# Mixture of experts after a graph layer: the experts' second product turned round, two tiles behind the first, with four buffers

### What does this kernel compute?

```python
def ffn(x, Wr, W1s, b1s, W2s, b2s, W1p, b1p, W2p, b2p):   # D=128, F=512, E=8, K=2
    shared = gelu(x @ W1s + b1s) @ W2s + b2s
    rw = softmax(x @ Wr); topw, topi = top_k(rw, K)
    topw = topw / sum(topw)
    mask = sum(one_hot(topi, E) * topw[..., None], axis=-2)
    h = gelu(einsum('bsd,edf->bsef', x, W1p) + b1p)
    priv = einsum('bsef,efd->bsed', h, W2p) + b2p
    return shared + einsum('bsed,bse->bsd', priv, mask)
x = x + gnn(layernorm(x), adj, ...)
x = x + ffn(layernorm(x), ...)
```

### Which lines change?

The tiles are 71 where they were 72. The second product takes the activations as weights, in blocks of 128 rows, and the expert's second matrix as the moving side, so the result comes out with rows on partitions: 24 matmuls of 128 columns, where there were 12 of 256. The bias comes from one matmul of 256 columns ahead of them, from a table of bias rows for all experts, 590 KB in DRAM, that one load brings in at the start in place of two small ones. The turning back and ScalarE's copy of the result are gone; VectorE scales straight out of PSUM. ScalarE makes one high part and VectorE one low part a tile, of 128x1024. The second product runs two tiles behind the first, with four buffers for the hidden values and their parts. TensorE reads four experts' numbers at a time, and the loops go four tiles a turn. The lines that are taken out of the engines' bodies are in the listing above.

```diff
-RTILES = TOP * TOKENS // RB + E
+RTILES = TOP * TOKENS // RB + E - 1
+TTILES = RTILES // 4 * 4 + 4
...
-        b2_rows = sb("b2_rows", [P, D], F16)
+        b2_rows = sb("b2_rows", [P, E + 1, D], F16)
...
+        hid4 = (axT[:, 0:FC, 0:RB], axT[:, 0:FC, RB:2 * RB],
+                xnT[:, :, :].rearrange("p c n -> p (c n)").rearrange("p (f n) -> p f n", f=FC),
+                diag[:, :, :, :].rearrange("p c t n -> p (c t n)").rearrange("p (f n) -> p f n", f=FC))
+        parts4 = [buf[:, :, :, :].rearrange("p w f n -> p (w f n)").rearrange("p (b w f n) -> p b w f n", b=2, w=2, f=FC)[:, b, :, :, :]
+                  for buf in parts for b in range(2)]
...
+        def tiles(engine, body, first, after):
+            for i in range(first, 4):
+                body(i, i % 4, i)
+            with engine.Fori(4, RTILES // 4 * 4 - 3, 4) as t:
+                for j in range(4):
+                    body(t + j, j, None)
+            for i in range(RTILES // 4 * 4, RTILES + after):
+                body(i, i % 4, i)
...
-            sp.dma_start(b2_in[:, :], b2).then_inc(s_const, 16)
-            sp.dma_start(b2_f[:, :], b2s).then_inc(s_const, 16)
+            sp.dma_start(b2_f, b2).then_inc(s_const, 16)
...
+            def gelus(t, j, i, q):
+                if q == 0 and (i is None or i >= 4):
+                    act.wait_ge(s_down, t - 3)
+                act.wait_ge(s_up, 2 * t + q + 1)
+                for f in (2 * q, 2 * q + 1):
+                    last = nc.scalar.activation(hid4[j][:, f, :], bank[:, 2 * (j % 2) + q, RB * (f % 2):RB * (f % 2 + 1)],
                                                 ACT.Gelu, bias=bias_t[:, f, bass.ds(t, 1)], scale=UNSCALE)
...
+                last.then_inc(s_hid, 1)
+            def high(t, j):
+                act.wait_ge(s_hid, 2 * (t + 1))
+                nc.scalar.activation(parts4[j][:, 0, :, :], hid4[j], ACT.Copy, scale=HS).then_inc(s_high, 1)
+            def body(t, j, i):
+                if has(i, 0, RTILES):
+                    gelus(t, j, i, 0)
                 if has(i, -1, RTILES):
...
+                    high(t - 1, (j - 1) % 4)
+                if has(i, 0, RTILES):
+                    gelus(t, j, i, 1)
             act.wait_ge(s_sh_down, 2 * HALF)
...
+            tiles(act, body, 0, 1)
...
+                flat = b2_rows[:, :, :].rearrange("p e d -> p (e d)")
+                V.tensor_scalar(flat, b2_f, BS, None, ALU.mult).then_inc(s_b2, 1)
                 dve.wait_ge(s_b2, 1)
...
+                low = slice(LOW_ROW, 2 * LOW_ROW)
+                V.scalar_tensor_tensor(flat[low, :], b2_f[low, :], BS, flat[low, :], ALU.mult, ALU.subtract).then_inc(s_b2, 1)
...
+            def rows_in(t, j, i):
+                c = j % 2
+                dve.wait_ge(s_xt[c], 16 * (t // 2 + 1) if i is not None else 8 * t + 8 * (2 - c))
+                V.tensor_copy(xtail[:, bass.ds(t, 1), :, :].rearrange("p a h w -> p (a h) w"), xt[:, c, :, D:RW]).then_inc(s_xtail, 1)
+                dve.wait_ge(s_xtT_ps, t + 1)
+                V.tensor_scalar(xth[:, c, :], bank[:, 6 + c, 0:RB], XS, None, ALU.mult).then_inc(s_xth, 1)
+                dve.wait_ge(s_xth, t + 1)
+                V.scalar_tensor_tensor(xtl[:, c, :], bank[:, 6 + c, 0:RB], XS, xth[:, c, :], ALU.mult, ALU.subtract).then_inc(s_xtl, 1)
+            def hidden_low(t, j):
+                dve.wait_ge(s_high, t + 1)
+                V.scalar_tensor_tensor(parts4[j][:, 1, :, :], hid4[j], HS, parts4[j][:, 0, :, :],
+                                       ALU.mult, ALU.subtract).then_inc(s_low, 1)
+            def result(t, j, i):
+                c = j % 2
+                tail = xtail[:, bass.ds(t, 1), :, :].rearrange("p a h w -> p (a h) w")
+                if i is None or i >= 2:
+                    dve.wait_ge(s_ysent[c], 16 * RH * (t // 2) if i is not None else 16 * t - 16 * c)
+                V.tensor_copy(yid[:, c, :], tail[:, :, 0].bitcast(I32))
+                summed = dve.lower_val(t + 1)
+                V.scalar_tensor_tensor(yt[:, c, :, :], bank[:, 4 + c, 0:RH * D].rearrange("p (h d) -> p h d", d=D), UNSCALE2,
+                                       tail[:, :, 1:2].to_broadcast([P, RH, D]), ALU.mult, ALU.mult).then_inc(s_yt, 1)._wait_ge(s_down, summed)
+            def body(t, j, i):
                 if has(i, 1, RTILES):
...
+                    rows_in(t + 1, (j + 1) % 4, None if i is None else i + 1)
+                if has(i, -3, RTILES):
+                    result(t - 3, (j - 3) % 4, None if i is None else i - 3)
+                if has(i, -1, RTILES):
+                    hidden_low(t - 1, (j - 1) % 4)
+            tiles(dve, body, -1, 3)
...
+            def rows_in(t, j, i):
+                c = j % 2
+                pe.wait_ge(s_xt[c], 16 * (t // 2 + 1) if i is not None else 8 * t + 8 * (2 - c))
+                for h in range(RH):
+                    if h == 1 and (i is None or i >= 3):
+                        pe.wait_ge(s_hid, 2 * (t - 2))
+                    last = nc.tensor.transpose(bank[:, 6 + c, h * P:(h + 1) * P], xt[:, c, h, 0:D], ident)
+                last.then_inc(s_xtT_ps, 1)
+            def first_product(t, j, e):
+                c = j % 2
+                rows_split = pe.lower_val(t + 1)
+                for f in range(FC):
+                    ps = bank[:, 2 * c + f // 2, RB * (f % 2):RB * (f % 2 + 1)]
+                    wh, wl = (w[:, bass.ds(e, 1), f, :].rearrange("p a f -> p (a f)") for w in (w1_h, w1_l))
+                    first = MM(ps, wh, xth[:, c, :], start=True, stop=False)
+                    if f == 0:
+                        first._wait_ge(s_xtl, rows_split)
+                    MM(ps, wh, xtl[:, c, :], start=False, stop=False)
+                    last = MM(ps, wl, xth[:, c, :], start=False, stop=True)
+                    if f % 2:
+                        last.then_inc(s_up, 1)
+            def second_product(t, j, i, e):
+                c = j % 2
+                bank_free, low_done = pe.lower_val(t - 1), pe.lower_val(t + 1)
+                bias = MM(bank[:, 4 + c, 0:RH * D], b2_ones[:, :], b2_rows[:, bass.ds(e, 1), :].to_broadcast([P, RH, D]),
+                          start=True, stop=False, skip_group_check=True)
+                if i is None or i >= 2:
+                    bias._wait_ge(s_yt, bank_free)
+                for f in range(FC):
+                    wh, wl = (w[:, bass.ds(e, 1), f, :].rearrange("p a d -> p (a d)") for w in (w2_h, w2_l))
+                    for h in range(RH):
+                        ps = bank[:, 4 + c, h * D:(h + 1) * D]
+                        high, low = (parts4[j][:, w, f, h * P:(h + 1) * P] for w in range(2))
+                        first = MM(ps, high, wh, start=False, stop=False, skip_group_check=True)
+                        if f == 0 and h == 0:
+                            first._wait_ge(s_low, low_done)
+                        MM(ps, high, wl, start=False, stop=False, skip_group_check=True)
+                        last = MM(ps, low, wh, start=False, stop=(f == FC - 1), skip_group_check=True)
+                last.then_inc(s_down, 1)
+            def body(t, j, i, e_up, e_down):
                 if has(i, 1, RTILES):
...
+                    rows_in(t + 1, (j + 1) % 4, None if i is None else i + 1)
+                elif has(i, 0, RTILES):
+                    hold(pe, s_hid, 2 * (t - 1))
                 if has(i, 0, RTILES):
...
+                    first_product(t, j, e_up)
+                if has(i, -2, RTILES):
+                    second_product(t - 2, (j - 2) % 4, None if i is None else i - 2, e_down)
             pe.wait_ge(s_w2l, 3)
             pe.wait_ge(s_table, 1)
...
+            expert_of = [pe.alloc_register(f"expert_of_{j}") for j in range(4)]
+            before = [pe.alloc_register(f"expert_before_{j}") for j in range(2)]
+            def value(register):
+                return pe.snap(register, min_val=0, max_val=E)
+            pe.reg_load(expert_of, etab[0:1, 0:4])
+            e = [value(r) for r in expert_of]
+            for i in range(-1, 4):
+                body(i, i % 4, i, e[i % 4], e[(i - 2) % 4])
+            with pe.Fori(4, RTILES // 4 * 4 - 3, 4) as t:
+                for j in range(2):
+                    pe.reg_mov(before[j], expert_of[2 + j])
+                pe.reg_load(expert_of, etab[0:1, bass.ds(t, 4)])
+                e = [value(r) for r in before + expert_of]
+                for j in range(4):
+                    body(t + j, j, None, e[2 + j], e[j])
+            for j in range(2):
+                pe.reg_mov(before[j], expert_of[2 + j])
+            pe.reg_load(expert_of, etab[0:1, RTILES // 4 * 4:RTILES // 4 * 4 + 4])
+            e = [value(r) for r in before + expert_of]
+            for i in range(RTILES // 4 * 4, RTILES + 2):
+                j = i % 4 if i < RTILES // 4 * 4 + 4 else 4 + i % 4
+                body(i, i % 4, i, e[2 + j] if j < 4 else None, e[j])
```

More of the change, by code:

```diff
@@ L57 @@
 BS = 2.0 ** 6
+LOW_ROW = 32
 TWO_PI = 6.283185307179586
@@ L66 @@
```

(116 more changed lines are left out.)

10 lines of the change are left out of this document (removed).

### What did one profiled run look like?

How to read it: one execution, slowest core, us unless ns; L and a number is a source line. 1 busy time by engine, 2 the same in 40 slices (tenths; PEclk the granted TensorE clock), 3 DMA queues, 4 the chain that set the end, 5 groups by cost and what they waited for, 6 DMA issues and landing times.

```text
span 619.0 us, 17754 instructions
## 1 busy us (share of the span) xinstructions
PE 487.9 (79%) x4413; PEld 365.4 (59%) x4414; DVE 462.2 (75%) x1649; ACT 447.0 (72%) x960; POOL 323.3 (52%) x336
## 2 busy tenths in 40 slices
PE   1476565777766662599879999999999999997994
PEld 0355353555544442267667777777777777784773
DVE  6388888888878885496557777777777777774997
ACT  2385566665555764468569999999999999997882
POOL 4023677777776777683005565556555655565000
PEclk9988868777777775699989999999999999999999
DMA  6611222222223511102112222222222222221887
GB/s 166 169 27 40 73 62 66 68 64 68 70 79 90 145 45 47 37 31 69 36 35 83 74 79 75 79 75 79 75 72 82 73 81 69 84 65 47 284 285 237
DMA packets 60525, 53.92 MB, mean 87 GB/s; under 512 B 15426, under 2 KB 52555, under 8 KB 59476
## 3 DMA queue, kind: packets, MB, share of 16 engines
q1 hardware_dynamic: 51524, 34.57, 20.8%
q0 software_dynamic: 8976, 19.04, 8.7%
HBM read 29.30 MB, written 24.28 MB: 87 GB/s over the span
## 4 chain that ended last, share of the span: by engine, by line
PE 47%; POOL 20%; issue 14%; DVE 8%; DMA 5%; ACT 4%; SPq 1%; DVEq 0%; POOLq 0%; ACTq 0%
POOL expert_rows L456 15%; PE bank L1238 6%; PE bank L1239 5%; PE bank L1240 5%; PE bank L1216 5%; PE bank L1217 5%; PE bank L1218 5%; PE bank L1227 5%; POOL rstd L468 4%; DMA w_f<-w 3%; PE bank L1206 3%; DMA w_f<-expert_results 2%; PE bank L1154 1%; PE bank L1153 1%; PE bank L1152 1%
## 5 line engine op out<-in xcount | busy, mean ns | idle before, releaser
L496 POOL DMA_INDIRECT expert_results<-xn,yid x144 | 142.1, 987 | 142.3 <-DVE xn L1025 119.4
L456 POOL DMA_INDIRECT expert_rows<-rowbuf,pos x128 | 135.4, 1058 | 59.7 <-issue 36.3
L618 ACT ACTIVATE axT<-bank,bias_t 128x256 f32<-128x256 f32 x288 | 119.4, 465 | 19.0 <-PE bank L1218 13.2
L1075 PE MATMUL bank<-axT,xnT 128*64 128x128 f32 (+1 forms) x768 | 69.4, 345 | 26.3 <-ACT axT L532 26.3
L1216 PE MATMUL bank<-xth,w_h 128*128 128x256 f16 x288 | 79.2, 275 | 0.9 <-DVE xtl L1014 0.9
L1217 PE MATMUL bank<-xtl,w_h 128*128 128x256 f16 x288 | 79.3, 275 | 0.0
L1218 PE MATMUL bank<-xth,w_l 128*128 128x256 f16 x288 | 79.2, 275 | 0.0
L518 ACT ACTIVATE rowbuf<-acc,shift,rstd 128x256 f32 (+1 forms) x64 | 33.2, 590 | 63.3 <-DMA expert_rows<-rowbuf,pos 40.7
L1075 PEld LDWEIGHTS bank<-axT,xnT 128*64 128x64 f32 x768 | 55.6, 187 | 38.8 <-ACT axT L532 18.4
L1000 DVE SCALAR_TENSOR_TENSOR is_rel<-axT,is_rel 128x512 f16<-128x512 f32 x72 | 50.0, 694 | 32.1 <-ACT is_rel L626 32.1
L1000 DVE SCALAR_TENSOR_TENSOR hid_parts<-axT,hid_parts 128x512 f16<-128x512 f32 x72 | 49.9, 693 | 27.8 <-ACT hid_parts L626 27.8
(11 more groups left out here) (180 smaller groups left out, 1375.1 us busy)
## 6 DMA issues: line engine op xcount, KB each, us to landing
xt<-expert_rows SPq DMA_DIRECT2D x72, 130.0 KB, 2.3
w_f<-expert_results SPq DMA_DIRECT2D x8, 1024.0 KB, 5.9
acc<-x SPq DMA_DIRECT2D x16, 256.0 KB, 3.1
out<-acc SPq DMA_DIRECT2D x8, 512.0 KB, 3.8
w_f<-w SPq DMA_DIRECT2D x1, 2304.0 KB, 17.0
expert_results<-xn,yid POOLq DMA_INDIRECT x144
adj_sb<-adj SPq DMA_DIRECT2D x16, 128.0 KB, 2.5
expert_rows<-rowbuf,pos POOLq DMA_INDIRECT x128, 2.3
```

The lines of the kernel that those rows point to most:

```text
L456: nc.gpsimd.indirect_dma_start(out=rows_dram[:, :], out_offset=bass.IndirectOffsetOnAxis(ap=pos[:, c, t, j:j + 1], axis=0), in_=rowbuf[:, ...
L496: nc.gpsimd.indirect_dma_start(out=results_dram[:, :], out_offset=bass.IndirectOffsetOnAxis(ap=yid[:, c, h:h + 1], axis=0), in_=yt[:, c, h ...
L618: last = nc.scalar.activation(hid[:, f, RB * c:RB * (c + 1)], bank[:, 2 * c + f // 2, RB * (f % 2):RB * (f % 2 + 1)], ACT.Gelu, bias=bias_ ...
L1075: MM(out_ps, xnT[:, c, n * NODES:(n + 1) * NODES], axT[:, rels[0]:rels[-1] + 1, n * NODES:(n + 1) * NODES], start=(n < 2), stop=False, ski ...
```

### How fast was the old version?

| what | value |
|---|---|
| time, median of three runs | 620.61 us |
| profiled execution, its own time | 620.82 us |
| its span in the profile | 619.0 us |
| TensorE matmuls (PE), busy | 487.9 us, 79% |
| TensorE weight loads (PEld), busy | 365.4 us, 59% |
| VectorE (DVE) busy | 462.2 us, 75% |
| ScalarE (ACT) busy | 447.0 us, 72% |
| GpSimd (POOL) busy | 323.3 us, 52% |
| TensorE's share of the chain that ended last | 47% |

### What was predicted before the run?

TensorE was taken to bound the experts: 72 tiles at 3.42 us becoming 71 at 3.03 us saves 31 us, with 2 us given back at start and drain, making 592 us, range 585 to 604 us.

### Did it help?

New time over old: 0.967, so faster.

The changed kernel takes 600.37 us (median of four runs, 595.29 to 602.18) against 620.86 us; the ratio is 0.967, with a 95% interval of 0.963 to 0.971, so the change makes the kernel 3.3% faster. The four runs lie 7 us apart, where those of before lie 1.6 us apart; why is open.

A forecast was written before the change was run, and what follows sets the result against it.

The forecast's parts named there:

- the price of the turned product: Experts' second product on TensorE: 24 matmuls of 128 columns at 0.056 us each cost 1.34 us; a tile needs 2.98 us.
- The fear that weights addressed by a register might issue at the pace of wide matmuls: Experts' short matmuls on TensorE: at 0.109 us each, a tile takes 4.3 us, about 680 us total; chance of slower 0.05.
- The price of 0.43 us for the turning back: Old expert tile on TensorE: turning back the result takes about 0.43 us more, after a wait for ScalarE's copy.
- ScalarE and VectorE fit beneath TensorE's 3 us a tile: Expert tiles: ScalarE's Gelus about 1.7 and copy 1.06 us, VectorE's difference 1.23 beside about 1.4, both closely under TensorE.
- 0.05 us a tile for reading experts and loop turns: Expert tiles on TensorE: allowance of 0.05 us a tile on top of 2.98, so 3.03 us.
- 2 us for the start and the deeper drain: Both ends of the expert stage: larger bias load, longer bias-row preparation and deeper drain give back an estimated 2 us.
- 31 us less: Whole expert stage: 72 tiles at 3.42 are 246 us, 71 at 3.03 are 215 us, a saving of 31 us.

### Why was the prediction right, and which term was too small?

**The main cause.** TensorE's order of work sets the pace of the routed experts, and its tile fell from 3.44 to 3.10 us (means from 350 to 500 us). With one tile less, that is 27.6 us from the stage's first rows to its last tile's. What went is the turning back of the result, and the waiting that came with it. In a tile of before, the last matmul ahead of the turning back starts at 403.23 us and the first one behind it here:

```profile
403.86 0.27 PE L1216 MATMUL bank<-xth,w_h 128*128 128x256 f16 x1
```

That is 0.63 us where such a step is 0.11. Over the 43 such places from 350 to 500 us it cost 0.50 us a tile: 0.27 for the two transposes and 0.23 of waiting for ScalarE's copy. Another 0.07 us went by ahead of the second product. So TensorE's own steps were about 3.1 of the 3.44 us, and the rest was waiting; the new tile has 2.98 us of steps and, on the mean, a gap of 0.12. No run edits the kernel of before, so this side is read from its trace alone.

That TensorE paces the changed kernel is shown from both sides: with two transposes put back a tile inside a turn (four tiles, one pass of the loop) took the full 0.22 us more (3.20 instead of 2.98), and with a third of the second product left out it fell to 2.59 to 2.70 us and the kernel to 583.6 us. The gain in pace hangs on the order as well: with the second product one tile behind instead of two, TensorE waited about 0.5 us for VectorE in every second tile, a tile took 3.44 us again and the kernel 615.1 us.

**Right: the price of the turned product.** The prediction took 0.056 us for a matmul of 128 columns from the shared expert, and 2.98 us for a tile. The trace has 2.98 us between tiles inside a turn. The fear that weights addressed by a register might issue at the pace of wide matmuls, 0.109 us, did not come true. The price of 0.43 us for the turning back is the duration of two transposes that overlap, not the distance to the next matmul (0.27 us and the wait); the forecast does not rest on it, since the new tile was added up from its own parts.

**Right: ScalarE and VectorE fit beneath TensorE's 3 us a tile.** ScalarE fell from 46.3 to 40.4 us in 50, and VectorE still waits for ScalarE about 0.5 us or more before a difference.

**Too small: 0.05 us a tile for reading experts and loop turns.** It measured 0.12: 3.10 instead of 2.98. TensorE stands 0.43 us once in four tiles; with the four experts' numbers read in the middle of the turn instead of at its head the gap was gone, the tiles of the loop took 2.98 us, and the stage was 6.6 us shorter (the kernel took 588.7 us).

**Too small, and the larger part: 2 us for the start and the deeper drain.** In the profiled execution 8.9 us came back: 1.1 at the start, 6.8 from the last tile's rows to the end of the last scatter, 1.0 behind it. Only the 6.8 us stand out. In the profiled executions of the changed kernel and of its five variants, all with the same code up to the stage, the stage begins at 309.8 to 312.3 us, where it began at 311.1 before, and the span ends 48.1 to 50.3 us after the last scatter, where it was 49.3. So the larger bias load shows no cost, and the end of the kernel follows the last scatter.

The prediction asked of each engine whether it fits under 3 us a tile, and not GpSimd, whose scatters nobody touched. But VectorE's one difference of 128x1024 takes 1.23 us where there were two of 0.69, and a scatter that starts under it ends 0.82 us after its end. So the mean scatter went from 0.99 to 1.25 us, and GpSimd, which used to wait for results, stood still in the stage for hardly more than the 0.30 us between two scatters. In the stage that costs nothing, since the pace is TensorE's: with the difference made in two halves scatters took 1.04 us and the tile still 3.12.

At the end it counts, because the results can be read back only when the last scatter has landed. Of the 6.8 us, 1.1 are TensorE's own deeper drain (10.6 us from the last tile's rows to its last expert matmul, where it was 9.5). As for the rest, the last four scatters are all held, 1.70 to 2.00 us each where a free one takes 0.96; before, only the last one was. How much of it the whole difference costs is not shown. With the halves, made there and in the two shared groups behind the tiles, the stretch of 22.8 us was 17.9 and the kernel took 593.7 us. But with the difference whole it was 18.3 us with two transposes put back, 17.9 with a third of the second product left out, 17.5 with the second product one tile behind and 20.6 with the experts' numbers read in the middle of the turn. Fewer of the last four scatters were held in each of them; what decides when they come is open.

The sum was 31 us less and 2 us more; it came to 27.6 less and 8.9 more in the profiled execution. The forecast of 592 us was thus 8 us short of the median of 600.37 us, which its range of 585 to 604 us holds. That it holds owes something to luck: the range was not drawn with GpSimd in mind.

**Not settled:** why the changed kernel's four runs lie 7 us apart. Those with the experts' numbers read early lie 8 us apart, those of the other four variants 2 to 3 us. The first two have the longest drain in their profiled executions (22.8 and 20.6 us), which points to the last scatters; no run shows it.

### What carries over to other kernels?

When an engine gets longer instructions, look also at the engines that nobody touched, and at the last tiles apart from the steady ones: a delay that the pace hides in the middle is paid in full where the next stage waits for the last item. A chain of waits that runs through a full engine does not prove that it sets the pace; lighten the engine that you believe in and see whether the period moves. A read of registers at the head of a loop's turn left a gap here, and in the middle of the turn it left none.

### What did the hardware show that was not expected?

GpSimd's scatter is held by VectorE's running difference, not slowed by it. In the changed kernel 71 of the 142 scatters start during a difference, and each ends 0.82 to 0.85 us after the difference's end, whether it started 0.12 us into it (547.97 and 548.09) or 0.64 us (405.08 and 405.72); the other 71 take 0.95 to 0.97 us. The other way round nothing is held: 48 differences start 0.34 to 0.81 us into a scatter, and take their 1.22 or 1.23 us as the others do. The Trainium skill, "SBUF — State Buffer", section "Who interferes with whom", has a rule that bears on it: a VectorE instruction with two inputs in SBUF contends with a GpSimd instruction that reads SBUF, and the port pair that they share is an exclusive lock. By that rule, the trace agrees where the difference comes first; the difference reads two tensors in SBUF, the scatter its row numbers. Where the scatter comes first, no run here shows a lock.

The gap at the head of a turn depends on what lies ahead of it: 0.43 us beyond the usual step in the changed kernel, and 1.17 us where the second product had 16 matmuls of 128 columns instead of 24 (a step of 1.23 us against 0.06). With two transposes more in each tile it was about 0.3 us. That TensorE's queue covers part of the read is argued from this, not shown.
